# A fused cross-attention and feed-forward kernel: the projection of Q and K four steps ahead, the maxima's scores 12 units ahead

**Profile.** One profiled execution on the slowest core, in us unless ns is written; L12 is line 12 of the kernel. 1 busy time (PEld: TensorE's weight loads), 2 busy tenths in 40 slices (PEclk: granted clock), 3 DMA queues, 4 the chain that ended last, 5 costly groups with the idle time before them and its releaser, 6 DMA issues.

```text
span 431.2 us, 7445 instructions
## 1 busy us (share of the span) xinstructions
PE 298.5 (69%) x2692; PEld 118.7 (28%) x2692; DVE 248.3 (58%) x461; ACT 210.4 (49%) x439; POOL 235.0 (55%) x306
## 2 busy tenths in 40 slices
PE   0504669494959697685959594969567877199995
PEld 0201223131323232222313131323122223046652
DVE  4354845364848475655647382847374713569992
ACT  1300145464636463544545472646353776148871
POOL 2492652806687957656464857384612234645551
PEclk9999999877778686969677796868695999669996
DMA  8658362626364472827273635445472011001111
GB/s 278 232 126 158 69 127 71 95 66 124 89 104 121 70 152 43 159 65 136 71 135 78 114 103 88 122 70 117 61 141 42 26 31 31 27 0 51 49 49 51
DMA packets 51380, 40.32 MB, mean 94 GB/s; under 512 B 8580, under 2 KB 44484, under 8 KB 51344
## 3 DMA queue, kind: packets, MB, share of 16 engines
q1 hardware_dynamic: 49248, 37.75, 41.0%
q10 hardware_dynamic: 2096, 2.10, 1.5%
HBM read 24.37 MB, written 15.20 MB: 92 GB/s over the span
## 4 chain that ended last, share of the span: by engine, by line
PE 53%; issue 18%; DMA 10%; ACT 8%; DVE 5%; POOL 4%; SPq 2%; POOLq 0%; ACTq 0%; DVEq 0%
PE psum L504 15%; PE psum L534 14%; ACT probs L422 5%; PE psum L540 4%; PE psum L565 4%; PE psum L624 4%; DMA qkx<-qk_scr 3%; PE psum L644 3%; PE psum L597 2%; PE psum L577 2%; ACT qk_lin L431 2%; DMA qkx<-in_ones 2%; PE psum L588 2%; DMA m_scr<-m_parts 2%; DVE mx L687 2%
## 5 line engine op out<-in xcount | busy, mean ns | idle before, releaser
L687 DVE TENSOR_REDUCE mx<-psum 128x4 f32<-128x1024 f32 x128 | 154.5, 1216 | 122.0 <-PE psum L540 120.9
L422 ACT ACTIVATE probs<-psum 128x512 f32<-128x512 f32 x256 | 145.7, 598 | 145.3 <-PE psum L534 144.5
L534 PE MATMUL psum<-qkx 50*128 50x256 bf16 x512 | 106.8, 322 | 78.0 <-issue 61.5
L540 PE MATMUL psum<-qkx 48*128 48x256 bf16 x512 | 107.4, 335 | 12.9 <-DMA qkx<-qk_scr 8.6
L504 PE MATMUL psum<-probs,vx 128*32 128x256 f32 x1024 | 98.1, 464 | 2.0 <-issue 2.0
L534 PEld LDWEIGHTS psum<-qkx 50*128 50x128 bf16 x512 | 36.7, 103 | 163.8 <-issue 97.9
L540 PEld LDWEIGHTS psum<-qkx 48*128 48x128 bf16 x512 | 36.5, 106 | 22.1 <-DMA qkx<-qk_scr 8.7
L322 POOL TENSOR_TENSOR qk_cos<-qk_lin,rotation 128x512 f32<-128x512 f32 x16 | 20.4, 1273 | 40.3 <-ACT qk_lin L431 40.3
L342 POOL TENSOR_TENSOR o_norm<-o_raw,r_den 128x512 f32<-128x512 f32 x16 | 20.3, 1268 | 30.1 <-DMA r_den<-r_scr 30.0
L306 POOL TENSOR_SCALAR f_ve<-f_mv 128x1 f32<-128x1 f32 x16 | 3.1, 192 | 56.7 <-DVE f_mv L704 56.6
L504 PEld LDWEIGHTS psum<-probs,vx 128*32 128x32 f32 x1024 | 22.2, 118 | 37.2 <-issue 36.6
(11 more groups left out here) (76 smaller groups left out, 378.1 us busy)
## 6 DMA issues: line engine op xcount, KB each, us to landing
qkx<-qk_scr SPq DMA_DIRECT2D x32, 384.0 KB, 6.4
qk_scr<-parts SPq DMA_DIRECT2D x64, 128.0 KB, 2.4
qk_scr<-parts SPq DMA_DIRECT2D x16, 256.0 KB, 2.1
r_den<-r_scr SPq DMA_DIRECT2D x16, 256.0 KB
ctx_t<-in_ctx SPq DMA_DIRECT2D x16, 128.0 KB, 2.5
out_y<-x_all SPq DMA_DIRECT2D x16, 128.0 KB, 1.7
x_all<-in_x ACTq DMA_DIRECT2D x1, 1536.0 KB, 15.8
w_f<-in_w_t SPq DMA_DIRECT2D x2, 704.0 KB, 10.9
```

The source lines that it names most:

```text
L422: nc.scalar.activation(probs[:, (2 * i + b) % SLOTS, hp, e].rearrange("p k t -> p (k t)"), psum[:, S2 + u % 2, :], ACT.Exp, scale=float(HC ...
L534: mm2 = mm(psum[:, S2 + e, T * k:T * k + T], qkx[64 * e:64 * e + ROWS + MROWS, s, 1, g, P * k:P * k + P], qkx[64 * e:64 * e + ROWS + MROWS ...
L540: mm1 = mm(psum[:, S1 + 2 * (g1 % 2) + e1, T * k:T * k + T], qkx[64 * e1:64 * e1 + ROWS, p1 % SLOTS, 0, g1, P * k:P * k + P], qkx[64 * e1: ...
L687: nc.vector.tensor_reduce(mx[:, p1 % SLOTS, :, g1, :], psum[:, S1 + 2 * (g1 % 2):S1 + 2 * (g1 % 2) + 2, :].rearrange("p e (k t) -> p e k t ...
```

**Old kernel.**

| what | value |
|---|---|
| median of 3 runs | 431.58 us (425.77 to 435.97) |
| the profiled execution: time, span | 433.04 us, 431.2 us |
| TensorE (PE) busy | 298.5 us (69%) |
| VectorE (DVE) busy | 248.3 us (58%) |
| GpSimd (POOL) busy | 235.0 us (55%) |
| ScalarE (ACT) busy | 210.4 us (49%) |
| mean granted TensorE clock | 0.837 |
| DMA qkx<-qk_scr, issue to landing | 6.4 us, 32 transfers of 384 KB |
| first projection of Q and K begins | 13.35 us |
| first score with subtracted maxima begins (step 0) | 53.20 us |
| the chain that ended last | PE 53%, issue 18%, DMA 10% |

**Task.**

```python
x = x + attention(layernorm(x), ctx)      # x, ctx: (32, 64, 256); 8 heads of 8 channels, over 256 positions
x = x + ffn(layernorm(x))                 # w1, w3: (704, 256), w2: (256, 704)

# attention
q = rotary(split_heads(Wq @ xn + bq)); k = rotary(split_heads(Wk @ c + bk)); v = split_heads(Wv @ c + bv)
out = Wo @ (softmax(q @ k.T / sqrt(8)) @ v) + bo
# ffn; bitlinear quantizes its input per row to 8 bits and its weight to -1, 0, 1
h = silu(bitlinear(x, w1)) * bitlinear(x, w3)
y = bitlinear(h, w2)
```

**Patch.** Q and K of pair `i+4` are projected in step `i` (LEAD), the pipeline starts one step earlier (-5), and the maxima's scores run 12 units ahead, so that those of pair `i+2` begin at unit 4 of step `i`. `qkx` and `ctx_t` have four buffers instead of three, and pair `i+3` is loaded in step `i`. The transposition of the maxima stands at unit 6 (before: 9), ahead of the projection of V, now at unit 9 (before: 7). In GpSimd's queue the products with cosine and sine come first in a step. In SyncE's queue the load of the softmax reciprocals comes first, and the reload of the maxima follows the store of the reciprocals. The wait for the ones moves from before the first step to step 0; the weights' sums move to step -1. The normalization of x on GpSimd is multiply-add with a shift instead of subtract-multiply. Feed-forward buffers share the space of the float weights.

```diff
-AHEAD = 8
+CTX_SLOTS = QKX_SLOTS = 4
+AHEAD = 12
+
+LEAD = 4
-AT_QK, AT_V, AT_MT, AT_WO = 0, 7, 9, 13
+AT_QK, AT_MT, AT_V, AT_WO = 0, 6, 9, 13
-AT_BIAS, AT_O_COPY, AT_V_COPY, AT_M_HI = 2, 7, 8, 10
-AT_M_LO, AT_RDEN, AT_X1 = 10, 11, 14
+AT_BIAS, AT_M_HI, AT_O_COPY, AT_V_COPY = 2, 7, 8, 10
+AT_M_LO, AT_RDEN, AT_X1 = 8, 12, 14
+AT_SET_UP = 9
-FIRST_STEP = -4
+FIRST_STEP = -LEAD - 1
+BANK_USES = (("qk", LEAD, "qk_biased", 2), ("mt", 1, "m_lo_done", 1), ("v", 2, "v_copied", 2), ("wo", -2, "x1_done", 1))
+def bank_freed(i, stage):
+    at = len(BANK_USES) * i + [use[0] for use in BANK_USES].index(stage)
+    for n in range(at - 1, len(BANK_USES) * FIRST_STEP - 1, -1):
+        _, ahead, signal, times = BANK_USES[n % len(BANK_USES)]
+        pair = n // len(BANK_USES) + ahead
+        if live(pair):
+            return signal, times * (pair + 1)
+    return None
...
# SyncE, step i
-                if live(i + 4) and i + 4 >= 2:
-                    if i + 4 >= SLOTS:
-                        sp.wait_ge(S["v_ready"], i + 2)
-                    load_ctx(i + 4)
-                if live(i + 2):
-                    p, slot = i + 2, (s + 2) % SLOTS
-                    sp.wait_ge(S["parts_stored"], 80 * (p + 1))
-                    ...
                 if live(i - 2):
                     sp.wait_ge(S["rden_stored"], 16 * (i - 1))
                     ...
+                if live(i + LEAD - 1):
+                    p, slot = i + LEAD - 1, (i + LEAD - 1) % QKX_SLOTS
+                    sp.wait_ge(S["parts_stored"], 80 * (p + 1))
+                    if p >= QKX_SLOTS:
+                        sp.wait_ge(S["s2_ready"], UNITS * (p - QKX_SLOTS + 1))
+                    ...
+                if live(i + LEAD + 1) and i + LEAD + 1 >= 2:
+                    p = i + LEAD + 1
+                    if p >= CTX_SLOTS:
+                        sp.wait_ge(S["v_ready"], p - CTX_SLOTS + 1)
+                    load_ctx(p)
...
                     sp.wait_ge(S["m_lo_done"], p + 1)
                     sp.dma_start(m_scr[p % 2].rearrange("r m t -> m r t"), m_parts[:, :, :]).then_inc(S["m_stored"], 16)
+                if live(i - 1):
+                    sp.wait_ge(S["rden_done"], i)
+                    sp.dma_start(r_scr.rearrange("h (k n) -> (h k) n", n=DEN), rden_cols[:, :]
+                                 ).then_inc(S["rden_stored"], 16)
+                if live(i + 1):
+                    p, slot = i + 1, (i + 1) % QKX_SLOTS
                     sp.wait_ge(S["m_stored"], 16 * (p + 1))
                     for e in range(2):
                         sp.dma_start(qkx[64 * e + ROWS:64 * e + ROWS + MROWS, slot, 0].rearrange("r g t -> r (g t)"),
...
# GpSimd
-                    nc.gpsimd.tensor_scalar(xn[:, p % SLOTS, :], x_all[:, p, :], mean_var[:, p, 0:1], rstd[:, p:p + 1],
-                                            ALU.subtract, ALU.mult).then_inc(S["xn_pool"], 1)
+                    nc.gpsimd.tensor_scalar(xn[:, (p + 1) % SLOTS, :], x_all[:, p + 1, :], rstd[:, p + 1:p + 2],
+                                            shift[:, p + 1:p + 2], ALU.mult, ALU.add).then_inc(S["xn_pool"], 1)
...
# TensorE
-                    if u == AT_QK and live(i + 3):
-                        p = i + 3
-                        ...
+                    if u == AT_QK and live(i + LEAD):
+                        p = i + LEAD
+                        wait_bank(i, "qk")
...
             pe.wait_ge(S["qk_loaded"], 16)
-            pe.wait_ge(S["ones_loaded"], 32)
```

More of the change, by code:

```diff
@@ L117, in xattn_ffn @@
         x_all = sb("x_all", [P, PAIRS, T])
-        ctx_t = sb("ctx_t", [P, SLOTS, T])
+        ctx_t = sb("ctx_t", [P, CTX_SLOTS, T])
         bn_raw = sb("bn_raw", [P, PAIRS, 6])
@@ L130, in xattn_ffn @@
         parts = sb("parts", [P, SLOTS, PARTS, 2, T], BF16)
-        qkx = sb("qkx", [P, SLOTS, 2, G, T], BF16)
+        qkx = sb("qkx", [P, QKX_SLOTS, 2, G, T], BF16)
         vx = sb("vx", [P, SLOTS, ST, 2, HP, 2, QC])
@@ L158, in xattn_ffn @@
         S = {n: sem(n) for n in names}
-        qkx_loaded = [sem(f"qkx_loaded{s}") for s in range(SLOTS)]
-        ctx_loaded = [sem(f"ctx_loaded{s}") for s in range(SLOTS)]
+        qkx_loaded = [sem(f"qkx_loaded{s}") for s in range(QKX_SLOTS)]
+        ctx_loaded = [sem(f"ctx_loaded{s}") for s in range(CTX_SLOTS)]
         m_loaded = [sem(f"m_loaded{b}") for b in range(2)]
@@ L175, in xattn_ffn @@
         f_xqt = sb("f_xqt", [P, 2, KT1, P], BF16)
-        f_silu = sb("f_silu", [P, 2, HALF])
-        f_h = sb("f_h", [P, 2, HIDDEN])
+        f_h = w1_f
+        f_silu, f_hq = w3_f[:, 0].rearrange("p (k n) -> p k n", k=2), w3_f[:, 1].bitcast(BF16).rearrange("p (k n) -> p k n", k=2)
         f_hmax = sb("f_hmax", [P, 1])
@@ L197, in load_ctx @@
             def load_ctx(pair):
-                sp.dma_start(ctx_t[:, pair % SLOTS, :], ctx_v[pair]).then_inc(ctx_loaded[pair % SLOTS], 16)
+                sp.dma_start(ctx_t[:, pair % CTX_SLOTS, :], ctx_v[pair]).then_inc(ctx_loaded[pair % CTX_SLOTS], 16)
             sp.dma_start(qk_consts[:, :], qk_in).then_inc(S["qk_loaded"], 16)
@@ L207, in _ @@
                 sp.dma_start(qkx[64 * e + ROWS:64 * e + ROWS + MROWS, :, 1].rearrange("r s g t -> r s (g t)"),
-                             ones_in.unsqueeze(1).broadcast_to([MROWS, SLOTS, G * T])).then_inc(S["ones_loaded"], 16)
+                             ones_in.unsqueeze(1).broadcast_to([MROWS, QKX_SLOTS, G * T])).then_inc(S["ones_loaded"], 16)
             sp.dma_start(ident[:, :], ident_in).then_inc(S["ident_loaded"], 16)
@@ L236, in step @@
                                  r_scr.unsqueeze(1).broadcast_to([HEADS, HROWS, 2 * T])).then_inc(S["rden_loaded"], 16)
+                if live(i + LEAD - 1):
[3 more added lines that the diff above has]
+                        sp.wait_ge(S["s2_ready"], UNITS * (p - QKX_SLOTS + 1))
+                    heads = qk_scr[p % SLOTS].rearrange("(z g e f) j h t -> e (f j h) (z g) t", z=2, g=G, e=2)
+                    for e in range(2):
+                        sp.dma_start(qkx[64 * e:64 * e + ROWS, slot].rearrange("r z g t -> r (z g) t"), heads[e]
+                                     ).then_inc(qkx_loaded[slot], 16)
+                if live(i + LEAD + 1) and i + LEAD + 1 >= 2:
[3 more added lines that the diff above has]
+                    load_ctx(p)
                 if live(i - 1):
@@ L242, in step @@
                 if live(i + 1):
-                    p, slot = i + 1, (s + 1) % SLOTS
+                    p = i + 1
                     sp.wait_ge(S["m_lo_done"], p + 1)
                     sp.dma_start(m_scr[p % 2].rearrange("r m t -> m r t"), m_parts[:, :, :]).then_inc(S["m_stored"], 16)
+                if live(i - 1):
[4 more added lines that the diff above has]
+                    p, slot = i + 1, (i + 1) % QKX_SLOTS
                     sp.wait_ge(S["m_stored"], 16 * (p + 1))
@@ L250, in step @@
                                      ).then_inc(m_loaded[p % 2], 16)
[L251 to L258, removed]
+                if live(i + LEAD):
+                    p, slot = i + LEAD, (i + LEAD) % SLOTS
+                    sp.wait_ge(S["part3_done"], p + 1)
+                    sp.dma_start(qk_scr[slot][:, 0:2], parts[:, slot, 0:2]).then_inc(S["parts_stored"], 16)
                     q, k = slice(0, QK_ROWS), slice(QK_ROWS, 2 * QK_ROWS)
                     for rows, own, high in ((q, 2, 4), (k, 4, 2)):
-                        sp.dma_start(qk_scr[s][rows, own:own + 2], parts[rows, s, 1:3]
+                        sp.dma_start(qk_scr[slot][rows, own:own + 2], parts[rows, slot, 1:3]
                                      ).then_inc(S["parts_stored"], 16)
-                        sp.dma_start(qk_scr[s][rows, high:high + 2],
-                                     parts[rows, s, 0:1].broadcast_to([QK_ROWS, 2, 2, T])
+                        sp.dma_start(qk_scr[slot][rows, high:high + 2],
+                                     parts[rows, slot, 0:1].broadcast_to([QK_ROWS, 2, 2, T])
                                      ).then_inc(S["parts_stored"], 16)
@@ L289, in norm_scales @@
                 pool.wait_ge(S["rstd_ready"], g + 1)
[L290 to L295, removed]
+                nc.gpsimd.tensor_tensor(shift[:, first:last], mean_var[:, first:last, 0], rstd[:, first:last], ALU.mult
+                                        ).then_inc(S["mean_scaled"], 1)
+                pool.wait_ge(S["mean_scaled"], g + 1)
+                nc.gpsimd.tensor_scalar(shift[:, first:last], shift[:, first:last], -1.0, 0.0, ALU.mult, ALU.add
+                                        ).then_inc(S["shift_ready"], 1)
             def step(i, s):
@@ L301, in step @@
                     pool.wait_ge(S["table_loaded"], 16)
-                if i == FIRST_STEP + 2:
-                    norm_scales(2)
+                p, slot = i + LEAD, (i + LEAD) % SLOTS
+                if live(p):
+                    pool.wait_ge(S["qk_biased"], 2 * (p + 1))
+                    lin = qk_lin[:].rearrange("p h t -> p (h t)")
```

(89 more changed lines are left out.)

5 lines of the change are left out of this document (removed).

**Forecast.** The prediction took TensorE's queue, with its wait for qkx halfway through each step, to bound the steady steps. Saving 5.5 us times 14, 77 us, from 431.6 us gave about 354 us, range 337 to 380.

**Outcome.** Change in run time: -10.4%.

The changed kernel takes 385.79 us (median of 4 runs, 382.07 to 388.06) against 431.0 us before (425.77 to 435.97); the ratio is 0.896 (0.882 to 0.909). It is faster by 45 us, where 77 us were forecast. 385.79 us lies above the range of 337 to 380 us.

A forecast was written before the change was run, and what follows sets the result against it.

The forecast's parts named there:

- the wait at unit 8: Halfway through each step TensorE waits for the load of qkx, 61.5 us; loading earlier removes about 5 us per step, 70 us.
- the half clock behind the wait: After the gap TensorE runs at about half speed; without it, up to 1.7 us more saved per step, 24 us together.
- 5.5 us saved in each of 14 steps, 77 us: Steady steps: 5.5 us less in each of 14 steps, 77 us together, taking 431.6 us to about 354 us.
- a step of 14.5 us instead of 20: Steady step: TensorE wants 13 us, VectorE 11.5, GpSimd 12.3 to 15.5; with imperfect interlocking, 14.5 us taken.
- the start: Before the steady steps: no wait for the ones (13.3 us), but one projection more (7.7 us of GpSimd): about even.
- The end: Steps 16 to 18 and the feed-forward stage, 99 us from 332 us on, stay as they were.
- Half speed throughout, 385 us: Rival: TensorE stays at half speed even without the gap; a step about 16.5 us, total near 385 us; no separate chance.
- The wait returns at unit 0 with 5 us per step, 439 us: Rival: maxima's reload stands behind the reciprocals' store in SyncE's queue; longer start adds 7 us; slower at all: 0.02.

**Why the prediction was right in direction and mechanism, and wrong in size.**

The main cause of the gain is that Q and K of a pair are projected one step earlier, four steps ahead instead of three, so that their load (qkx) lands before TensorE needs it. TensorE's 14 stops of 3.4 to 6.3 us, one per step, are gone, and the 14 steps from the start of step 0 to the output projection of pair 11 took 217.1 us instead of 279.6. With this step of distance taken back and all else of the change kept, the kernel took 505.2 us instead of 385.8 (there the load is also wanted 4 units earlier than before the change, so this is not the price of the step alone). With the distance kept, the scores for the maxima back at 8 units ahead and the bank's old turn, it took 387.3 us. The new order of GpSimd's queue and the cheaper normalization were not taken back by themselves.

**Right: the wait at unit 8 was the load of qkx, and it goes.** The profile called it "issue" in 13 of 14 steps, 61.5 us. Two things named it: the time from the load's issue to TensorE's restart (177.78 to 185.08), and the one step in which the trace did put it down to that load (5.27 us at 105.82). A third settles it. In each of the 14 steps TensorE restarts 0.1 us behind the landing of the load's second transfer, as in this piece of the chain before the change (start, us, what), which ends at 105.74:

```profile
98.66 7.08 DMA qkx<-qk_scr
```

In the changed kernel the load lands near 201 us, some 8 us before its use. The second saving that the forecast named, the half clock behind the wait, came in part: TensorE was busy 19.5 us less, where up to 24 us were forecast.

**Not seen: two loops of the same length.** The forecast treated the wait as a load issued too late. It was a closed loop through SyncE, which works off its queue in order: load of qkx, TensorE's units 8 to 12, reciprocals, only then the stores of the next parts, their landing, next load, 20.5 us. With the stores merely moved ahead in the queue, the kernel before the change lost that wait and won nothing: 433.4 us against 429.1. The same stores then held up the reload of the maxima at unit 0, 66.0 us in 16 waits, in a loop through the projection, GpSimd, the stores and that reload, 20.4 us. A pair's way from projection to use was too long for the steps that it had. Reordering moved the wait, and one more step of distance removed it.

**The step that failed: 5.5 us saved in each of 14 steps, 77 us.** The forecast took a step of 14.5 us instead of 20. In the profiled executions the 14 steps saved 62.5 us, 4.5 us each, and a step took 15.7 us. These 14.5 us, 8.4 us at the start and 3.2 us at the end, both forecast as nothing, are the 26.1 us by which the profiled execution missed the forecast (380.3 us of span, where 431.2 less 77 is 354.2). The profiled execution was the fastest of four; the rest of the 32 us by which the median missed is the spread of the runs. Two things made the steps longer.
- The stop ahead of the first value matmuls of unit 8, about 1.5 us in 15 steps. They need the attention output's bank, and the change had moved ScalarE's copy out of that bank from unit 7 to unit 8. The diff shows this move, and the forecast passed it over. With the copy back at unit 7 the stops fell from 23.1 to 12.8 us and the kernel took 378.1 us. A step at full clock stayed at 14.84 us all the same (14.85 in the changed kernel); what fell was TensorE's time at half clock, in one of twelve steps instead of six.
- Without the 5 us gap TensorE didn't stay at full speed. Steps at a granted clock of 0.80 (part of the time at 1.2 GHz, the rest at 2.4) took 17.5 and 16.8 us. Those at 1.00 took 14.5 to 15.5 us, but for two of 16.68 and 16.64 us; in the chain of the second a small gather of the softmax denominators stood for 5.6 us. Before the change the clock fell in 13 of the 14 gaps of 3.4 to 6.3 us. After it, it still fell in six of twelve steps, each time within 2 us behind a stop of 1.25 to 2.0 us, while other stops of 1.25 and 1.6 us went without a fall. The Trainium skill's page "TensorE: Matmul & The Clock Gate" has a section "A second HAM failure mode: psum-queue depth-cycling", which says of another kernel that frequent short idle spells between groups of matmuls made the clock swing. The trace agrees so far: in the run with the shorter stops the mean clock was 0.944 instead of 0.918. Why some stops bring a fall and others don't stays open.

**Mis-sized: the start, forecast even, measured 8.4 us later.** The forecast set the removed wait for the ones against one more projection. The first projection did start earlier (7.2 us instead of 13.4). But the context's load now stood behind the load of qkx in SyncE's queue, so the third projection waited 18.3 us for it, and GpSimd stood 8.0 us. The weights' sums moved into the middle of the first maxima and held VectorE from 53 to 58 us. Step 0 began at 61.6 us instead of 53.2. With both as before it began at 54.0 us, which is the "about even" of the forecast. So the order in the queue and the place of the sums cost 7.6 us together; their shares were not measured.

**The end.** The forecast left the 99 us from the output projection of pair 11 on, with steps 14 and 15 in them, as they were. They took 101.6 instead of 98.4 us. In the two steps up to the output projection of pair 13 it lost 5.0 us (25.3 us became 30.3, at a mean clock of 0.75 instead of 0.96), and behind them it won 1.8 us. That was seen in the profiled run alone.

**The rivals.** "Half speed throughout, 385 us" met the number by accident: the clock was 0.92 on average, and steps at full clock are there. "The wait returns at unit 0 with 5 us per step, 439 us" did not happen in the changed kernel (4.2 us of such waits in all), but it is just what the kernel before does when only its queue is reordered.

Taken together, the start, the copy and the maxima's reload (ahead of the reciprocals' store again) put back gave 365.8 us, 20 of the 32 us that the forecast had too much. Its profiled execution says where the rest lies. Start and end together were 1.2 us better than forecast, but the 14 steps saved 65.3 us instead of 77; a step took 15.4 us. Six steps in its middle, all at full clock, took 14.84 to 15.97 us, so the clock alone is not what is left. The chain points to small transfers, above all the store of the maxima; that was not tested.

**What to carry to other kernels.**

When a pipeline stands once per step, follow the loop around: through which queues does the restart of one step lead to the next wait? If the queue's order is one of its links, look for the loop that would bind behind it before reordering; moving a store ahead here exchanged a wait of 5 us for another of 5 us. One more step of distance loosened both loops here at once. And read every small constant that moves with the large one: a copy one unit later cost about 8 us, by the traces in clock lost behind the longer stop, for a step at full clock took the same time with either; a load one place further back in its queue and the later sums of the weights cost 7.6 us of the start.

**What the runs showed of the hardware.**

- Small transfers became slow when the large loads moved next to them. The 16 KB store of the maxima took a median of 1.4 us to land before the change and 3.4 us after it; the gather of the denominators held the chain for 5.6 us once. Both are issued by SyncE behind the 768 KB of qkx. The store issued at 213.54 us, with the load still under way, took 3.8 us, the one at 70.8 us, with none under way, 1.4 us. The Trainium skill's page "DMA: Bandwidth & Descriptors", section "Queues, rings and completion order", says that on each DMA engine the descriptors of one issuing engine are consumed in the order of the ring. These numbers agree with it; no run changed the store's place alone.
- The 128 KB load of the context took 7.4 us behind the load of qkx, against 2.5 us ahead of it before the change, and 2.4 us in the kernel with the old order put back.
- The normalization on GpSimd, 128x256 float, took 1.22 us as subtract and multiply before the change, and 0.55 us as multiply and add after it (12 times each).
